# One softmax batch of nine tiles behind the last roots, in place of a batch of five early and a batch of four late

**Profile.** One profiled execution on the slowest core, in us unless ns is written; L12 is line 12 of the kernel. 1 busy time (PEld: TensorE's weight loads), 2 busy tenths in 40 slices (PEclk: granted clock), 3 DMA queues, 4 the chain that ended last, 5 costly groups with the idle time before them and its releaser, 6 DMA issues.

```text
span 1028.8 us, 20505 instructions
## 1 busy us (share of the span) xinstructions
PE 1007.2 (98%) x7183; PEld 939.8 (91%) x7183; DVE 911.2 (89%) x1272; ACT 357.0 (35%) x752; POOL 769.8 (75%) x670
## 2 busy tenths in 40 slices
PE   8997999999999999999999999999999999999997
PEld 6886799999999999999999999999999999999995
DVE  5787799999999999999999999999999999999996
ACT  3666533233333233333233332333332333322321
POOL 3445397787777887777887777877778877778874
PEclk9997899999999999999999999999999999999999
DMA  7420011111011111111110111110111100111001
GB/s 245 163 65 12 10 41 41 41 41 38 24 41 41 41 41 28 33 41 41 41 41 23 39 41 41 41 41 20 41 41 41 41 26 35 41 41 41 20 1 55
DMA packets 23573, 45.66 MB, mean 44 GB/s; under 512 B 1830, under 2 KB 5306, under 8 KB 23556
## 3 DMA queue, kind: packets, MB, share of 16 engines
q1 hardware_dynamic: 22980, 44.39, 14.3%
q10 hardware_dynamic: 576, 1.05, 0.3%
HBM read 44.05 MB, written 1.39 MB: 44 GB/s over the span
## 4 chain that ended last, share of the span: by engine, by line
PE 91%; DVE 4%; POOL 2%; ACT 2%; issue 1%; DMA 1%; ACTq 0%; DVEq 0%; POOLq 0%
PE ps L1147 20%; PE ps L1149 20%; PE ps L1148 20%; PE ps L1129 8%; PE ps L1128 8%; PE ps L1130 8%; POOL x_sb L423 1%; DMA early<-in_L_gnn_W_comb_dram 1%; PE ps L1175 1%; PE ps L1177 1%; PE ps L1044 1%; DVE attn L930 1%; DVE normed L904 1%; PE ps L1096 1%; PE ps L1113 1%
## 5 line engine op out<-in xcount | busy, mean ns | idle before, releaser
L904 DVE SCALAR_TENSOR_TENSOR skip<-ps,attn_cur,skip 128x640 f32<-128x640 f32 x496 | 404.2, 878 | 37.4 <-PE ps L1149 37.4
L904 DVE SCALAR_TENSOR_TENSOR normed<-ps,attn_cur,normed 128x640 f32<-128x640 f32 x496 | 399.5, 875 | 37.4 <-PE ps L1149 37.4
L674 ACT ACTIVATE adj_sb<-ps,attn_cur 128x256 f32<-128x256 f32 x374 | 157.5, 473 | 598.6 <-PE ps L1130 589.4
L395 POOL TENSOR_TENSOR early<-early,adj_sb 128x512 f32<-128x512 f32 x189 | 232.9, 1233 | 161.0 <-ACT adj_sb L674 161.0
L1147 PE MATMUL ps<-v_hi,t_hi 128*128 128x256 f32 x896 | 252.7, 282 | 4.3 <-ACT maskT L602 2.2
L1147 PE MATMUL ps<-y_hi,t_hi 128*128 128x256 f32 x896 | 252.8, 282 | 2.1 <-DVE skip L904 1.5
L1149 PE MATMUL ps<-y_hi,t_lo 128*128 128x256 f32 x896 | 252.1, 281 | 0.0
L1148 PE MATMUL ps<-v_lo,t_hi 128*128 128x256 f32 x896 | 251.8, 281 | 0.0
L1149 PE MATMUL ps<-v_hi,t_lo 128*128 128x256 f32 x896 | 251.5, 281 | 0.0
L1148 PE MATMUL ps<-y_lo,t_hi 128*128 128x256 f32 x896 | 251.3, 280 | 0.0
L1147 PEld LDWEIGHTS ps<-v_hi,t_hi 128*128 128x128 f32 x896 | 168.8, 188 | 11.1 <-ACT maskT L602 2.4
(11 more groups left out here) (149 smaller groups left out, 1366.5 us busy)
## 6 DMA issues: line engine op xcount, KB each, us to landing
v_raw<-_L_ffn_value_weight_dram SPq DMA_DIRECT2D x64, 512.0 KB, 3.7
adj_sb<-in_adj_dram SPq DMA_DIRECT2D x10, 677.0 KB, 4.3
x_sb<-in_x_dram SPq DMA_DIRECT2D x2, 512.0 KB, 6.3
out_dram<-b_rep SPq DMA_DIRECT2D x6, 128.0 KB, 1.7
early<-in_L_gnn_W_comb_dram ACTq DMA_DIRECT2D x2, 256.0 KB, 6.7
adj_sb<-in_adj_dram SPq DMA_DIRECT2D x1, 391.4 KB
early<-in_L_gnn_W_self_dram ACTq DMA_DIRECT2D x1, 256.0 KB, 3.4
early<-in_L_gnn_W_nb_dram ACTq DMA_DIRECT2D x1, 256.0 KB, 4.9
```

The source lines that it names most:

```text
L395: return nc.gpsimd.tensor_tensor(plain_acc[:, t], plain_acc[:, t], scaled[t], ALU.add)
L674: last = nc.scalar.activation(to[:, e].rearrange("p (j c) -> p j c", j=2), src[:, e], ACT.Copy, scale=cols(e))
L904: return nc.vector.scalar_tensor_tensor(a, five_at(q, h, e, r), scalar(r, t, e), a, ALU.mult, ALU.add)
```

**Starting point.**

| | before |
|---|---|
| median of 3 runs | 1031.45 us (1031.21 to 1032.72) |
| the profiled execution | 1030.53 us |
| its span in the profile | 1028.8 us |
| TensorE busy | 98% of the span |
| VectorE busy | 89% |
| ScalarE busy | 35% |
| GpSimd busy | 75% |

**Task.**

```python
h = layernorm(x)
agg = mask @ h / max(deg, 1)                       # mask = adj > 0, 1354 x 1354
x = x + relu(concat(h @ W_self + b_self, agg @ W_nb + b_nb) @ W_comb + b_comb)
z = layernorm(x)
d = norm(z[:, None, :] - positions[None])          # 1354 x 128 distances
attn = softmax(scales / (d + 0.1))                 # over the 128 experts
out = einsum('tn,td,nde->te', attn, z, value_weight)   # 128 matrices of 256 x 256
x = x + out @ out_W.T + out_b
```

**Change tried.** The early batch of exponents (tiles 0 to 4, in loop step 7, with their weights in step 9) is left out. Tiles 0 to 8 get their exponents in one batch behind the root of tile 10, then their weights; tiles 9 and 10 follow as before, one batch each. The order of VectorE's work follows: `interactions` always stand behind the scaling of their loop step, and nine sums are inverted ahead of the first set of additions. The first scaling of a plain tile moves behind the nine weights and the rest of the token mixing, the third one behind the last two weights.

```diff
@@ exponents
-                act.wait_ge(negated, (5, 9, 10, 11).index(b) + 1)
+                act.wait_ge(negated, (9, 10, 11).index(b) + 1)
@@ ScalarE, loop over s
-                if s == 8:
-                    deviation()
                 if s + 2 < TILES:
                     evacuate_mask(s + 2)
                 if s >= 1:
                     turned_tokens(s - 1)
                 if s in (6, 8):
                     high_mixed_tokens((s - 6) // 2)
-                if s != 8:
-                    deviation()
+                deviation()
...
-                if s == 7:
-                    exponents(0, 5)
                 if s == 9:
                     act.wait_ge(v_in[1], 16)
                     act.wait_ge(agg, TILES)
                     high_raw(1)
-                    for t in range(5):
-                        weights(t)
 
             distances(9)
             turned_tokens(LAST)
             high_mixed_tokens(SETS - 2)
             distances(10)
-            exponents(5, 9)
-            first_plain(0)
-            for t in range(5, 9):
+            exponents(0, 9)
+            for t in range(9):
                 weights(t)
             high_mixed_tokens(SETS - 1)
-            first_plain(1)
+            first_plain(0)
             exponents(9, 10)
             exponents(10, 11)
-            first_plain(2)
+            first_plain(1)
             for t in range(9, TILES):
                 weights(t)
+            first_plain(2)
@@ VectorE, loop over s
-                if s >= 8:
-                    interactions(s - 3)
                 dve.wait_ge(std2, s + 1)
...
-                if 3 <= s < 8:
+                if s >= 3:
                     interactions(s - 3)
                 if s + 4 < TILES:
                     make_mask(s + 4)
-                if s == 8:
-                    for t in range(5):
-                        invert_total(t)
 
             interactions(8)
+            interactions(9)
+            for t in range(9):
+                invert_total(t)
             ramp_set(0)
-            interactions(9)
-            for t in range(5, 9):
-                invert_total(t)
             interactions(10)
             ramp_set(1)
```

**Effect.** Change in run time: +0.34%.

The changed kernel takes 1034.93 us (median of 8 runs, 1033.95 to 1035.32), the kernel before 1031.33 (8 runs, 1029.84 to 1032.72). The ratio is 1.0034 with a 95% interval of 1.0025 to 1.0043: 3.6 us slower. The profiled execution took 1034.77 us, its span is 1032.9 us.

The account below looks back on a forecast made before the run. TensorE was taken as the bound from about 130 us, which the change doesn't reach. The root 7 us earlier and 6.8 us coming back left TensorE 2 us late, 1.5 with earlier clock recovery: 1033.0 us, between 1030.3 and 1035.2.

Parts of the forecast that it names:

- What comes back behind the last root: On ScalarE ahead of the first additions: a load, nine exponents and the first five weights, 6.8 us in all.
- What goes away: Ahead of the last root: ScalarE's 4.6 us, five weights of 1.56 us, some clock loss; the root ends 7 us earlier.
- a clock that no longer falls: TensorE ran some 7 us at its lower clock after the mask wait; removing that was worth 3 us more.
- The wait for the last mask: The last mask and so TensorE waited 2.22 us behind ScalarE's early loads and exponents; this goes away.
- The low clock behind the gap: After some 9 us with nothing to do, TensorE was expected at the lower clock again from its seventh product at 105.7.
- that seventh product: Where TensorE last waits for VectorE, before at 110.90 us; preceding products would end at 112.9 us, 2 us later.
- the first additions: On VectorE, started at 100.18 us before; forecast to start at about 103.3, behind the exponents and first five weights.
- the products behind them: On TensorE at the lower clock: one product 0.64 us, first plain tile 2.7 us, six products 3.9 us, ending at 112.9.
- same: Outcome that the kernel's time stays the same: chance 0.48, against faster 0.11 and slower 0.41.

**Why the prediction was right in its mechanism and too small in its size.**

The main cause: the changed kernel is slower because the exponents and weights of five tiles went onto the one chain that TensorE waits on, between the last root of ScalarE and the first additions of VectorE, and cost more there than in their early place. The first additions need only the weights of tiles 3 and 4, and in the new order these stand behind nine exponents and three other weights: 6.6 us pass from the start of the batch (100.56 us) to the first addition (107.13 us), and TensorE stands still for 9.8 us. In the kernel before the additions began at 100.18 us, 3.5 us before the late batch did. With the exponents and weights of tiles 3 and 4 put first in the batch, and nothing else changed in what is computed, the kernel took 1031.49 us, the time of the kernel before.

- **What comes back behind the last root.** The prediction gave 6.8 us to a load of the function table, nine exponents and five weights, all ahead of the first additions; the trace has 6.6 us. This step held. That it is paid nearly in full by TensorE also held: with the seven other exponents and three other weights put behind the first additions, the kernel took 3.4 us less.
- **What goes away.** The prediction sized the removal by the two table loads and five exponents (4.6 us), the five weights and a clock that no longer falls (3 us), and put the last root 7 us earlier, at about 96.5 us instead of 103.7. It came 3.1 us earlier, at 100.66 us. This is the step that was mis-sized. The wait for the last mask did go, and TensorE ran at the high clock through the stretch from 77 to 92 us (1.00 granted for 0.77). But the chain then ran over VectorE, and there the addition to x_sb of the last tile stood beside a long subtraction of GpSimd and took 2.12 us instead of 0.42; TensorE waited 2.61 us behind it and fell to the lower clock. With GpSimd's two subtractions moved behind, the batch began at 96.79 us, where the prediction had put it, and the kernel took 1031.76 us. So the missing part of the gain, 3.8 us, is this collision (1.7 us) and TensorE's lower clock behind it (2.0 us, of which about 1.0 varies from one execution to another).
- **The kernel before had such collisions too** and lost nothing by them that shows on its chain: beside GpSimd's long subtractions VectorE's instructions at 93.98 and 98.50 us took 1.78 and 1.75 us, while the chain ran over ScalarE and TensorE. Shortening one engine's work made the other engine's delay count.
- **The low clock behind the gap.** The prediction expected it while TensorE stands still for the first additions, and it came (a product took 0.58 us for 0.38), but only from 109.65 to about 113.8 us. So TensorE reached the product at which it had last waited for VectorE in the kernel before (the seventh of set 0, second chunk) 5.9 us after it went on, not 7.2. The clock is the smaller part: with TensorE kept at work through the gap that product came about 0.6 us earlier and then waited 1.15 us for VectorE, and the kernel took 1033.83 us.
- **The sum.** With the softmax of the first five tiles left out altogether the kernel took 1026.84 us, 4.7 us less than before; the batch of nine gives 8.1 us back. The prediction had TensorE 2 us late at that seventh product and forecast a loss of 1.5; in the trace it was 4.6 us late there, because the first additions began 3.8 us later than forecast (107.13 for 103.3) and the products behind them were 1.3 us quicker. Measured were 3.6 us, 1034.93 for the 1033.0 that was forecast: inside the range, and slower clear of the noise, to which the prediction gave 0.41, less than the 0.48 for "same". That the time stayed inside the range, with less than half of the forecast 7 us gained on the last root, is in part luck: the quicker products gave some of it back.

**What to carry to other kernels.**

A batch that saves table loads can still lose. Here two loads of 1.28 us went, and the kernel became 3.6 us slower, because the first consumer waited for nine exponents and five weights where it needed two of each: count the wait of the first consumer beside the loads, and put what that consumer needs first in the batch. When work is taken off one engine, follow the chain onto the next engine before booking the gain, and look there for instructions that take longer than the same ones elsewhere, and for what runs beside them. What is taken off a chain and what is put on it can each be measured alone, by leaving the work out.

**What the runs showed of the hardware.**

Two instructions of VectorE that read two tensors from SBUF lasted until 0.1 to 0.3 us behind the end of the long subtraction of GpSimd beside them: the addition to x_sb took 2.12 us beside and 0.42 us alone, the reduction of the interactions 2.02 us and 0.29 us. The Trainium skill says so under "SBUF — State Buffer", section "Who interferes with whom": an instruction of VectorE with two inputs in SBUF contends with one of GpSimd that reads SBUF. For the two instructions with two inputs the trace agrees, with those numbers. A reciprocal with one input, the second half of which ran beside the second subtraction, took 0.95 us as everywhere. But in the kernel before an addition of a constant, with one input too, took 1.78 us beside such a subtraction and 0.22 us alone; no run here tests why:

```profile
93.98 1.78 DVE L929 TENSOR_SCALAR attn<-attn 128x128 f32<-128x128 f32 x1
```

```profile
93.27 2.41 POOL L386 TENSOR_TENSOR y_lo<-v_raw,y_hi 128x1024 fp32r<-128x1024 f32 x1 [0.53 <-ACT y_hi L555]
```

TensorE's granted clock fell to the lower of its levels (0.50, 1.2 GHz) behind a wait of 2.6 us at 90 to 93 us in the changed kernel, but not at the same moment in every execution: from 92 to 100 us it was granted 0.59 in the changed kernel, and 0.70 to 0.72 in three variants that do the same work up to there. The last root came 1.0 to 1.1 us earlier in those three, with no other cause to be seen in the traces. When kernels differ by a microsecond, compare single executions from behind such a point, and not only by their ends.
